# Winograd-style ternary convolution with group norm: product 2 and the tile differences computed on GpSimd instead of VectorE

### What is the reference?

```python
def _ternary(w):
    t = _threshold(w)                       # 0.7 * mean(|w|)
    return jnp.sign(jnp.sign(w + t) + jnp.sign(w - t))

def _L0_conv_ref(x, W, b):
    alpha = _compute_alpha(W)               # mean |w| of the weights above t
    y = jax.lax.conv_general_dilated(x, alpha * _ternary(W), window_strides=(1, 1), padding='SAME',
                                     dimension_numbers=('NHWC', 'HWIO', 'NHWC'))
    return jax.nn.relu(y + b)

# x: (16, 56, 56, 256) float32, W: (3, 3, 256, 256); _gn: group norm with 32 groups of 8 channels
x = x + _L0_conv_ref(_gn(x), L0_conv_W, L0_conv_b)
```

### What was edited?

GpSimd gets product 2 and both tile differences of each unit from unit 2 (image 1) on. A new semaphore, u_2_made, counts product 2, and ScalarE waits for it where it reads or overwrites what product 2 writes or reads; the inner count u_in_made is now raised by product 4. GpSimd's own order of work puts the DMA issues (add_input) between them.

```diff
+            def product2(u):
+                pool.wait_ge(ba_made, u + 1)
+                pool.wait_ge(lo_in_made, inner_turn(u - 1))
+                pool.tensor_tensor(u_row(U, PLACE[2]), GB[:, :, 1], GB[:, :, 0], ALU.subtract).then_inc(u_2_made, 1)
+
+            def pool_differences(u):
+                slot = x_slot(u)
+                pool.wait_ge(u_in_made, inner_turn(max(u, HALVES + 1)))
+                pool.wait_ge(u_2_made, max(u, HALVES + 1) - 1)
+                if u == HALVES + 1:
+                    pool.wait_ge(u_out_made, u)
+                pool.wait_ge(x_loaded[slot], x_count(u))
+                pool.wait_ge(summed, u + 1)
+                for j in range(2):
+                    rows = X[:, slot, j].rearrange("p r (c t) -> p r c t", t=TILES)
+                    ins = pool.tensor_tensor(across(GB, j), rows[:, 0:2, :, 1:TILES], rows[:, 2:4, :, 0:TILES - 1],
+                                             ALU.subtract)
+                ins.then_inc(g_made, 1)
+
+            product2(2)
+            product2(3)
+            pool_differences(2)
+            add_input(0)
+            add_input(1)
+            pool_differences(3)
+            for u in range(4, UNITS):
+                add_input(2 * u - 6)
+                product2(u)
+                pool_differences(u)
+                add_input(2 * u - 5)
+            for k in range(2 * UNITS - 6, SUM_DVE):
+                add_input(k)
...
             def edges(u):
...
                 act.wait_ge(u_in_made, inner_turn(max(u, HALVES + 1)))
+                act.wait_ge(u_2_made, max(u, HALVES + 1) - 1)
...
             def high_inner(u):
...
                 act.wait_ge(u_in_made, inner_turn(u))
+                act.wait_ge(u_2_made, u - 1)
                 high(u, INNER, U[:, INNER], scale, hi_in_made)
...
             def high_pair(u, g):
...
+                if g:
+                    act.wait_ge(u_2_made, u - 1)
...
             def inner_products(u, fc=FC):
...
-                product4(fc, U, PLACE[4])
+                product4(fc, U, PLACE[4]).then_inc(u_in_made, 1)
...
-                product2(GB, U, PLACE[2]).then_inc(u_in_made, 1)
...
-            def outer_differences(u):
-                if u == HALVES + 1:
-                    dve.wait_ge(u_out_made, u)
-                dve.wait_ge(u_in_made, inner_turn(max(u, HALVES + 1)))
-                tile_differences(u)
...
                 else:
                     serve(2 * u - 4, u // 2)
-                    outer_differences(u)
                     outer_products(u)
                     low_inner(u)
```

More of the change, by code:

```diff
@@ L163, in build @@
         u_in_made = sem("u_in_made")
+        u_2_made = sem("u_2_made")
         hi_in_made = sem("hi_in_made")
@@ L231, in x_edge, with u_row @@
             return X[:, slot, :, r].rearrange("p j (c t) -> p j c t", t=TILES)[:, :, :, t]
+        def u_row(rows, n):
+            return rows[:, n].rearrange("p (j e) -> p j e", j=2)
         def across(tile, j):
@@ L314, in _, with add_input @@
                                channel_multiplier=-1).then_inc(consts_made, 1)
-            for k in range(SUM_DVE):
+            def add_input(k):
                 c, image, j = place_of(k)
@@ L753, in tile_differences @@
                 slot = x_slot(u)
-                if u >= HALVES:
-                    dve.wait_ge(x_loaded[slot], x_count(u))
-                    dve.wait_ge(summed, u + 1)
                 for j in range(2):
@@ L767, in edges @@
                                   ALU.subtract, ALU.mult).then_inc(edges_made, 1)
-            def u_row(rows, n):
-                return rows[:, n].rearrange("p (j e) -> p j e", j=2)
             def plane(tile, q):
@@ L928, in inner_products @@
                     scale_step(1, 0)
-                product4(fc, U, PLACE[4])
+                product4(fc, U, PLACE[4]).then_inc(u_in_made, 1)
                 if u == HALVES:
                     scale_step(1, 1)
-                product2(GB, U, PLACE[2]).then_inc(u_in_made, 1)
-                if u == HALVES:
                     scale_step(1, 2)
                     scale_step(1, 3)
-            def outer_differences(u):
-                if u == HALVES + 1:
-                    dve.wait_ge(u_out_made, u)
-                dve.wait_ge(u_in_made, inner_turn(max(u, HALVES + 1)))
-                tile_differences(u)
             def outer_products(u, fc=FC, image=None):
@@ L978, in _ @@
             low_pair(3, 1)
-            outer_differences(2)
             outer_products(2, FC2)
-            outer_differences(3)
             serve(3)
@@ L985, in _ @@
             inner_products(4)
-            outer_differences(4)
             outer_products(4, FC, 2)
```

### Where does the old version spend its time?

How to read it: one execution, slowest core, us unless ns; L and a number is a source line. 1 busy time by engine, 2 the same in 40 slices (tenths; PEclk the granted TensorE clock), 3 DMA queues, 4 the chain that set the end, 5 groups by cost and what they waited for, 6 DMA issues and landing times.

```text
span 805.8 us, 11776 instructions
## 1 busy us (share of the span) xinstructions
PE 769.1 (95%) x4704; PEld 457.5 (57%) x4704; DVE 710.7 (88%) x800; ACT 590.1 (73%) x712; POOL 55.2 (7%) x71
## 2 busy tenths in 40 slices
PE   0499999999999999999999999999999999999997
PEld 0256555555565555656555565655556555555554
DVE  7999999999899898989989898998989899898623
ACT  6998989777767777777777868777786877774232
POOL 0000000000000000000000000000000000000000
PEclk9999999999999999999999999999999999999999
DMA  8220988777687677777766778766677776654656
GB/s 356 80 81 1 253 303 240 193 194 207 212 227 208 206 168 192 214 227 200 221 197 176 203 208 235 200 206 178 177 221 220 200 226 197 178 120 127 154 120 200
DMA packets 24087, 155.66 MB, mean 193 GB/s; under 512 B 2784, under 2 KB 3296, under 8 KB 20064
## 3 DMA queue, kind: packets, MB, share of 16 engines
q0 software_dynamic: 8928, 49.78, 34.6%
q1 hardware_dynamic: 15104, 105.13, 34.1%
HBM read 103.52 MB, written 51.38 MB: 192 GB/s over the span
## 4 chain that ended last, share of the span: by engine, by line
PE 82%; ACT 6%; DVE 5%; DMA 4%; issue 3%; SPq 0%; ACTq 0%; DVEq 0%
PE PS L1067 81%; DMA out<-Y 2%; ACT Z L426 2%; ACT unread L379 1%; DMA X<-x 1%; DMA Y<-x 1%; DVE GB L748 1%; ACT Z L333 1%; ACT Z L337 1%; DVE Z L797 1%; DVE U L789 1%; PE PS L1040 0%; DVE FC L735 0%; DVE U L793 0%; DVE U L785 0%
## 5 line engine op out<-in xcount | busy, mean ns | idle before, releaser
L1067 PE MATMUL PS<-Z,filt 128*128 128x392 f16 (+1 forms) x4608 | 760.7, 326 | 2.8 <-DVE Z L797 1.5
L1067 PEld LDWEIGHTS PS<-Z,filt 128*128 128x128 f16 x4608 | 446.7, 97 | 308.8 <-issue 3.5
L797 DVE SCALAR_TENSOR_TENSOR Z<-U,scale,Z 128x3136 f16<-128x3136 f32 (+1 forms) x35 | 110.3, 3155 | 49.2 <-ACT Z L426 49.2
L497 ACT ACTIVATE Y<-PS,bias,alpha 128x784 f32<-128x784 f32 x61 | 61.2, 1003 | 59.1 <-PE PS L1067 58.2
L322 POOL DMA_DIRECT2D Y<-x x62 | 53.8, 868 | 735.1 <-ACT Y L497 644.7
L473 ACT ACTIVATE M<-PS 128x784 f32<-128x784 f32 x64 | 52.3, 818 | 66.0 <-PE PS L1067 66.0
L426 ACT ACTIVATE Z<-U,scale 128x3136 f16<-128x3136 f32 (+1 forms) x35 | 92.2, 2638 | 7.9 <-DVE scale L724 5.1
L379 ACT ACTIVATE unread<-X,neg_mean 128x3136 bf16<-128x3136 f32 x32 | 92.8, 2898 | 0.2
L361 ACT ACTIVATE X<-X 128x3136 f32<-128x3136 f32 x30 | 84.3, 2810 | 0.7 <-DMA X<-x 0.7
L827 DVE SCALAR_TENSOR_TENSOR PQD<-M,PS 128x784 f32<-128x784 f32 x64 | 61.7, 964 | 21.6 <-PE PS L1067 21.6
L426 ACT ACTIVATE Z<-U,scale_out 128x1568 f16<-128x1568 f32 x30 | 48.0, 1599 | 38.6 <-DVE U L779 38.6
(11 more groups left out here) (104 smaller groups left out, 343.9 us busy)
## 6 DMA issues: line engine op xcount, KB each, us to landing
X<-x SPq DMA_DIRECT2D x31, 1568.0 KB, 7.6
Y<-x POOLq DMA_DIRECT2D x62, 784.0 KB, 7.2
out<-Y SPq DMA_DIRECT2D x62, 784.0 KB, 4.0
Z<-w SPq DMA_DIRECT2D x3, 768.0 KB, 11.4
X<-x SPq DMA_DIRECT2D x2, 784.0 KB, 4.9
out<-Y SPq DMA_DIRECT2D x3, 392.0 KB, 4.5
out<-Y SPq DMA_DIRECT2D x2, 196.0 KB, 3.5
bias<-b SPq DMA_DIRECT2D x1, 1.0 KB, 12.5
```

Of the source, the lines that this page charges most:

```text
L497: ins = act.activation(Y[:, k % YSLOTS, 0:TILE:TILE - 1], outer_banks(k), ACT.Relu, bias=bias[:, c:c + 1], scale=alpha[:, :])
L797: dve.scalar_tensor_tensor(z_rows(slot, 1, h, places), source, factor[:, u // 2 % 2, h:h + 1], z_rows(slot, 0, h, places), ALU.mult, ALU.s ...
L1067: ins = pe.matmul(PS[:, bank, at:at + e - a], filt[:, i, kw, half, c * P:(c + 1) * P], Z[:, slot, part, half, PLACE[i], a:e], start=fresh ...
```

### How long did it take before?

| | |
|---|---|
| median of 3 runs | 808.06 us |
| the profiled execution's own time | 807.55 us |
| its span | 805.8 us |
| TensorE (PE) busy | 769.1 us, 95% |
| VectorE (DVE) busy | 710.7 us, 88% |
| ScalarE (ACT) busy | 590.1 us, 73% |
| GpSimd (POOL) busy | 55.2 us, 7%, almost all of it DMA issues |
| granted TensorE clock | 0.999 of full speed |
| chain that ended last | PE 82%, ACT 6%, DVE 5%, DMA 4%, issue 3% |

### Did it help?

The edit cost 0.91% of the run time.

The changed kernel takes 815.38 us (median of 4 runs, 814.54 to 816.64) against 808.32 us in the same comparison: ratio 1.0091, 95% interval 1.0075 to 1.0107. It is 7.1 us slower. Its profiled span is 813.3 us, 7.5 us longer.

A forecast was written before the change was run, and what follows sets the result against it. The prediction took TensorE to bound the kernel where the change acts, and summed 808.06 us + 0, less at most 1 us, to 808.0 us, range 806.8 to 815.0.

The forecast's parts named there:

- TensorE bounds the kernel, and the lighter VectorE can win at most 1 us.: After 100 us TensorE is busy 98.97 of 100 us, then all 100.00; only the idle 1.03 us can be won.
- 2.8 us a unit come off VectorE.: In each of 30 units VectorE loses product 2 (0.97 us) and two tile differences (0.91 us each), of about 24 us.
- None of it lies on the path that sets the end: The work taken off VectorE is off the critical path, so it adds 0 to 808.06 us; slack in odd units 0.6 us.
- GpSimd has 8.8 us for all three subtractions and needs some 5.4.: In odd units, 399.84 to 408.67 us, GpSimd has 3.2 times VectorE's time; estimated need 5.4 us at 1.96 times.
- The rival, hold-up at SBUF: GpSimd's differences delay the low part 1.2 us, losing 0.6 us in 14 images: 816.5 us; slower by over 0.2%, chance 0.30.

### Why was the prediction wrong?

The change made the kernel 7.1 us slower, mainly because a GpSimd subtraction holds up the VectorE instruction with two SBUF inputs beside it (product 1 takes 2.74 us in place of 1.03), and because this fell on images 1 to 3 (units 2 to 7), where VectorE had next to no idle time, 3 us in 140. About 1.7 of the 7.1 us are a wait of VectorE for GpSimd's result in unit 4, and the rest, some 5.4 us, is put down to this hold-up. The prediction was 808.0 us with a range up to 815.0, and 0.30 for slower; the time, 815.38 us, lies above the range.

- "TensorE bounds the kernel, and the lighter VectorE can win at most 1 us." TensorE does bound the steady part, and nothing was won there. With images 1 to 3 given back to VectorE the kernel took 807.98 us against 808.01.
- "2.8 us a unit come off VectorE." They came off, and over the whole kernel more came back: product 1 went from 1.03 to 2.46 us in the mean, two steps of serve from 0.56 to 0.94 and 0.88, 89.5 us in all against some 81 taken off; product 4, a small step of 128x2 elements and two low parts were lengthened too. VectorE's busy time rose from 710.7 to 733.7 us. As a sum over the kernel this term had the wrong sign.
- "None of it lies on the path that sets the end" is the step that failed. It was read from an odd unit at 400 us, with 3.20 us of idle VectorE in front of the low part, and taken to hold for all 30 units. The window row from 100 to 200 us, which was quoted for TensorE alone, has VectorE busy for 97.60 of 100 us: there what is added to VectorE makes the low part of Z later, and TensorE waits for it. After the change the low parts that TensorE waits for came 2.9, 2.4 and 2.7 us later in images 1, 2 and 3, 8.0 us in all, and TensorE stood idle for 1.79, 2.10 and 1.70 us in front of them, and nowhere later. With only these images on GpSimd the kernel took 816.45 us: the whole loss.
- "GpSimd has 8.8 us for all three subtractions and needs some 5.4." Undisturbed they take 1.86 us (product 2) and 1.75 us each (differences), 5.4 us together and 1.9 times VectorE's 0.97 and 0.91. This step held for GpSimd's own time; beside a VectorE instruction with two SBUF inputs product 2 took up to 3.40 us. The Trainium skill (GPSIMD Engine Reference, section 3.1, Elementwise — side-by-side cycle accounting) has 1.96 times for a two-input add; the trace agrees.
- The rival, hold-up at SBUF, was the right mechanism with the wrong place and count: 0.6 us in each of 14 images, 8.4 us, because the differences would last into the low part and start it 1.2 us late, a delay that no row had shown. In the steady part they did not: the low part waits for ScalarE there as before, with 0.38 us of VectorE's idle time left of 3.20. In images 1 and 2 they did, and the low part took 2.62 us in place of 1.84; but most of what was added to VectorE there was in product 1, product 4 and steps of serve, which the rival did not count. The 7.1 us come from 6 of the 30 units. The Trainium skill (SBUF — State Buffer, Who interferes with whom) says that a VectorE instruction with two SBUF inputs and a GpSimd one that reads SBUF exclude each other for the whole instruction, and that VectorE's with at most one such input, outside its two-port modes, is free. The trace agrees on both: product 1, beside GpSimd's 1.86 us, takes 2.74 us for its 1.03, and ends 0.83 us behind it, although its recorded start is 0.05 us ahead; and the step of serve that reads PSUM and one SBUF tile keeps its 0.55 us beside a GpSimd subtraction.

How the 7.1 us divide: product 2 alone on GpSimd cost 3.8 us, with no engine waiting for GpSimd's subtractions, so this half is hold-up. The differences alone cost 3.7 us. With unit 4's differences back on VectorE about 1.7 us of the 7.1 went away; there VectorE had stood idle for GpSimd for 3.6 us, since in that unit the outer products follow the inner ones at once. Image 2 then made the low part late by only 0.7 us, in place of 2.4, and images 1 and 3 by 2.8 and 2.7 us, much as in the changed kernel; in these two VectorE was busy for 2.4 and 2.3 us more than in the kernel before, though product 2 was off it, and in image 3 the differences too; that is hold-up. That hold-up alone can cost this much is shown by the kernel before with 18 GpSimd subtractions added on a scratch tile in units 2 to 7, whose results nobody uses: 824.02 us, 16 us slower, since nothing is taken off VectorE there.

TensorE's clock adds little to this. Behind the hole of 2.10 us the granted clock was 0.50 (1.2 GHz) from 133 to 136 us, and 36 matmuls took 1.7 us longer. But with only images 1 to 3 on GpSimd the clock stayed up there, and TensorE still opened image 3 at 182.85 us, against 182.58: its wait for the low part was 2.98 us in place of 1.70.

### What carries over to other kernels?

Before work goes to GpSimd, look up which VectorE instructions will run beside it and have two SBUF inputs: each can be lengthened by what is left of GpSimd's instruction, 0.2 to 1.7 us here, and the 1.7 us are more than the instruction moved had taken (0.9 us). Where an instruction with two SBUF inputs follows at once, as product 1 follows the row pairs here, the move can cost VectorE more than it saves: product 2 alone on GpSimd made the kernel 3.8 us slower. Judge the slack stage by stage with a window table of all engines, not from one steady unit: 3 us of idle VectorE in 140 was the number that decided here. A sum of VectorE's busy time over a stage does not settle it either: from 60 to 200 us it fell, from 137.00 to 131.57 us, partly because less of the work fell into that stretch and partly because VectorE waited in image 2. By these rows, work whose neighbours on VectorE have an input in PSUM should move without hold-up; no kernel here tested that. Where TensorE is full, as from 200 us on, the move brought nothing.

### What did the runs show of the hardware that was not expected?

- The hold-up goes both ways. In unit 4 of the changed kernel VectorE's low outer part came first, and GpSimd's product 2, started 0.17 us later, ended 1.73 us behind it and took 3.40 us in place of 1.86:

```profile
100.55 1.84 DVE L834 SCALAR_TENSOR_TENSOR Z<-U,scale_out,Z 128x1568 f16<-128x1568 f32 x1
100.72 3.40 POOL L334 TENSOR_TENSOR U<-GB 128x784 f32<-128x784 f32 x1 [8.00 <-DVE GB L791]
```

- Size does not protect: a statistics step on 128x2 elements with both inputs in SBUF, 0.15 us alone, took up to 1.71 us beside a subtraction in the changed kernel. The scale for the high part is computed behind it, and ScalarE's waits for the scale from 60 to 200 us grew from 4.4 to 8.2 us.
- Short holes of TensorE did not always bring the clock down. Behind 2.10 us (changed kernel), 3.01 us (unit 4's differences back on VectorE) and 3.20 us (scratch subtractions) the next 36 matmuls took 7.76 us; behind 2.09 and 2.98 us (images 1 to 3 only on GpSimd) they took 6.08 us, at full clock. What made the difference stays open.
